# A transformer layer on eight cores: first loads in order of first use, norm by halves, one output group ahead of LN2's transposes

### Which function is being tuned?

```python
# x: (2, 4096, 4096) fp32; 32 heads of 128; one shared K and V head
n  = layernorm(x)
Q, K, V = n @ Wq.T, n @ Wk.T, n @ Wv.T          # RoPE on Q and K
# windows of 512 keys at a stride of 256:
attn = sigmoid(Q K^T / sqrt(128)); attn /= sum(attn)
out  = attn @ V                                  # overlapping windows blended linearly
x  = x + layernorm(out @ Wo.T)
n2 = layernorm(x)
ffn = n2 @ base_W.T + 2 * sum over top 2 of 8 experts of gate * (n2 @ A_e) @ B_e
x  = x + layernorm(ffn)
```

### What does the change do?

1. The tokens of a tile come in three pieces (2048, 1024, 1024 columns) and not two; the last piece leaves two of the eight `bn_stats` behind it.
2. The normalization of a tile is two ScalarE instructions of 2048 columns; a group of transposes waits for its own half.
3. `wkv` comes in four pieces with a semaphore each. The tokens of tiles 1 and 2 are issued ahead of the `kcs` loads; `kcs` 2 and 3 follow later. `cosT` and `sinS` are issued when tile 4 has landed; the first Q weights wait for the first piece of tile 3 (before: the end of tile 2), the second for the first piece of tile 5 (before: its end).
4. The Q projection ends two attention steps sooner, and the filler matmuls start at step 123 (before: 125) in smaller portions.
5. Of the output projection's last slab the group of tile 6 runs whole ahead of LN2's first transposes (before: half behind them, half in t = 0), tile 7's takes those two places, so weight pieces 38 and 39 are issued in t = 0 (before: t = 1), and the `early` matmuls that read them run in t = 2 to 5 (before: 3 to 6).

```diff
@@ -188,9 +188,9 @@
     s_cs = P.sem("s_cs")
     s_id = P.sem("s_id")
     s_vm = P.sem("s_vm")
-    s_x = [[P.sem(f"s_x{i}{k}") for k in range(2)] for i in range(3)]
+    s_x = [[P.sem(f"s_x{i}{k}") for k in range(3)] for i in range(3)]
     s_kcs = [P.sem(f"s_kcs{i}") for i in range(4)]
-    s_wkv = P.sem("s_wkv")
+    s_wkv = [P.sem(f"s_wkv{i}") for i in range(4)]
     s_wq = [P.sem(f"s_wq{i}") for i in range(4)]
     s_f = P.sem("s_f")
     s_fa = P.sem("s_fa")
@@ -230,17 +230,17 @@
 
 
     ORDER = [2, 3, 4, 5, 6, 7, 8, 9, 0, 1, 10, 11]
-    xap_tok, t1_tok, krp_tok, x_half = {}, {}, {}, {}
+    xap_tok, xap_half, t1_tok, krp_tok, x_part = {}, {}, {}, {}, {}
+    X_PARTS = [(0, 2048), (2048, 3072), (3072, 4096)]
 
     def load_x(i):
         buf, ext = i % 3, ORDER[i]
-        x_half[i] = []
-        for k in range(2):
-            P.op("sync", lambda e, k=k: e.dma_start(
-                    out=xst[buf][:, 2048 * k:2048 * (k + 1)],
-                    in_=x_ext[ext * 128:(ext + 1) * 128, 2048 * k:2048 * (k + 1)]),
+        x_part[i] = []
+        for k, (c0, c1) in enumerate(X_PARTS):
+            P.op("sync", lambda e, c0=c0, c1=c1: e.dma_start(
+                    out=xst[buf][:, c0:c1], in_=x_ext[ext * 128:(ext + 1) * 128, c0:c1]),
                  waits=([xap_tok[i - 3]] if i >= 3 and k == 0 else []), inc=s_x[buf][k], inc_by=16)
-            x_half[i].append(tok(s_x[buf][k]))
+            x_part[i].append(tok(s_x[buf][k]))
 
     kcs_tok = {}
 
@@ -256,7 +256,7 @@
         buf, q = i % 3, i & 1
         for k in range(8):
             P.op("vector", lambda e, k=k: e.bn_stats(st[:, q, k, :], xst[buf][:, 512 * k:512 * (k + 1)]),
-                 waits=([x_half[i][k // 4]] if k % 4 == 0 else []), inc=(s_f if k == 7 else None))
+                 waits=([x_part[i][{0: 0, 4: 1, 6: 2}[k]]] if k in (0, 4, 6) else []), inc=(s_f if k == 7 else None))
         P.op("vector", lambda e: e.bn_aggr(mv[q], st[:, q, :, :]),
              waits=[tok(s_f)] + ([xap_tok[i - 2]] if i >= 2 else []), inc=s_f)
         P.op("vector", lambda e: e.tensor_scalar(lnv[q], mv[q][:, 1:2], EPS, None, ALU.add),
@@ -272,9 +272,12 @@
              waits=[tok(s_fa)], inc=s_fa)
         P.op("scalar", lambda e: e.activation(out=negmr[q], in_=mv[q][:, 0:1], func=AF.Copy, scale=rstd[q]),
              waits=[tok(s_fa)], inc=s_fa)
-        P.op("scalar", lambda e: e.activation(out=xn[q][:, :], in_=xst[buf][:, :], func=AF.Identity,
-                                              scale=rstd[q], bias=negmr[q]),
-             waits=[tok(s_fa)] + t1_tok.get(i - 2, []), inc=s_xap)
+        for k in range(2):
+            P.op("scalar", lambda e, k=k: e.activation(
+                    out=xn[q][:, 2048 * k:2048 * (k + 1)], in_=xst[buf][:, 2048 * k:2048 * (k + 1)],
+                    func=AF.Identity, scale=rstd[q], bias=negmr[q]),
+                 waits=([tok(s_fa)] + t1_tok.get(i - 2, [])) if k == 0 else [], inc=s_xap)
+            xap_half[(i, k)] = tok(s_xap)
         xap_tok[i] = tok(s_xap)
 
     def ln1_view(i):
@@ -294,7 +297,7 @@
             dt = 8 * g + k
             P.op("tensor", lambda e, k=k, dt=dt: e.transpose(
                     pb[:, k * 128:(k + 1) * 128], xn[q][:, dt * 128:(dt + 1) * 128], identB[:, :]),
-                 waits=([xap_tok[i], ID_READY] + t1_free[bk]) if k == 0 else [],
+                 waits=([xap_half[(i, g // 2)], ID_READY] + t1_free[bk]) if k == 0 else [],
                  inc=(s_t1 if k == 7 else None))
         t1_tok[i] = [tok(s_t1)]
         src = pb.rearrange("p (a b) -> p a b", a=8)
@@ -323,7 +326,8 @@
         for d in range(d0, d1):
             P.op("tensor", lambda e, d=d: e.matmul(
                     ps[2 + bk][:, 0:256], view(d, d + 1), wkv_s[:, d, :], start=(d == 0), stop=(d == 31)),
-                 waits=([WKV_READY] + ev_tok[i] + kvb_free[bk]) if d == 0 else [],
+                 waits=((ev_tok[i] + kvb_free[bk]) if d == 0 else [])
+                 + ([WKV_READY[d // 8]] if i == 0 and d % 8 == 0 else []),
                  inc=(s_kv if d == 31 else None))
         if d1 == 32:
             kv_tok[i] = tok(s_kv)
@@ -396,7 +400,7 @@
         reg = ps[4 + bk]
         cols = slice(512 * hf, 512 * (hf + 1))
         P.op("vector", lambda e: e.tensor_mul(qm1[:, :], reg, cosT_s[:, cols]),
-             waits=[ready, CS_READY, tok(s_rp)])
+             waits=[ready, cs_ready[0], tok(s_rp)])
         P.op("vector", lambda e: e.tensor_mul(qm2[0:64, :], reg[64:128, :], sinS_s[64:128, cols]))
         P.op("vector", lambda e: e.tensor_mul(qm2[64:128, :], reg[0:64, :], sinS_s[0:64, cols]),
              inc=s_rm)
@@ -406,6 +410,7 @@
         rp_tok[(h, hf)] = tok(s_rp)
 
     pending = []
+    cs_ready = []
 
     q_pos = [0]
     wq_late = []
@@ -434,21 +439,16 @@
 
     use_table(AF.Exp)
     load_x(0)
-    for h4 in range(2):
+    for h4 in range(4):
         P.op("gpsimd", lambda e, h4=h4: e.dma_start(
-                out=wkv_s[:, 16 * h4:16 * (h4 + 1), :],
-                in_=wkv[:, 4096 * h4:4096 * (h4 + 1)].rearrange("p (d c) -> p d c", d=16)),
-             waits=([x_half[0][1]] if h4 == 0 else []), inc=s_wkv, inc_by=16)
-    WKV_READY = tok(s_wkv)
-    P.op("gpsimd", lambda e: e.dma_start(out=cosT_s[:, :], in_=cosT[:, :]), inc=s_cs, inc_by=16)
-    P.op("gpsimd", lambda e: e.dma_start(out=sinS_s[:, :], in_=sinS[:, :]), inc=s_cs, inc_by=16)
-    CS_READY = tok(s_cs)
+                out=wkv_s[:, 8 * h4:8 * (h4 + 1), :],
+                in_=wkv[:, 2048 * h4:2048 * (h4 + 1)].rearrange("p (d c) -> p d c", d=8)),
+             waits=([x_part[0][1]] if h4 == 0 else []), inc=s_wkv[h4], inc_by=16)
+    WKV_READY = [tok(s_wkv[h4]) for h4 in range(4)]
+    load_x(1)
+    load_x(2)
     load_kcs(0)
-    load_x(1)
     load_kcs(1)
-    load_x(2)
-    load_kcs(2)
-    load_kcs(3)
 
     def start_stage(i):
 
@@ -470,10 +470,16 @@
             ln1_apply(i)
             if i + 3 < NTX:
                 load_x(i + 3)
+            if i < 2:
+                load_kcs(i + 2)
         if i == 1:
-            load_wq(0, [x_half[2][1]])
-        if i == 4:
-            load_wq(1, [x_half[5][1]])
+            load_wq(0, [x_part[3][0]])
+            P.op("gpsimd", lambda e: e.dma_start(out=cosT_s[:, :], in_=cosT[:, :]),
+                 waits=[x_part[4][2]], inc=s_cs, inc_by=16)
+            P.op("gpsimd", lambda e: e.dma_start(out=sinS_s[:, :], in_=sinS[:, :]), inc=s_cs, inc_by=16)
+            cs_ready.append(tok(s_cs))
+        if i == 3:
+            load_wq(1, [x_part[5][0]])
         if i == NTX:
             load_wq(4, t1_tok[NTX - 1])
             load_wq(5, t1_tok[NTX - 1])
@@ -737,7 +743,7 @@
     FILL_D = 30
     fill = [(t, d) for lo, hi in ((0, 24), (24, FILL_D)) for t in range(2) for d in range(lo, hi)] \
         + [(2, d) for d in range(24)]
-    FILL_TO = {125: 8, 126: 16, 127: 26, 128: 42, 129: 84}
+    FILL_TO = {123: 8, 124: 16, 125: 24, 126: 32, 127: 40, 128: 56, 129: 84}
     fill_pos = 0
     for k in range(NSTEP + 2):
         if k < NSTEP:
@@ -748,13 +754,14 @@
             sigmoid(k)
         ropes()
         if k < NSTEP:
-            while q_pos[0] < min(8 * len(Q_JOBS), Q_AHEAD + (448 * (k + 1) + 124) // 125):
+            while q_pos[0] < min(8 * len(Q_JOBS), Q_AHEAD + (448 * (k + 1) + 122) // 123):
                 q_next()
         if k in FILL_TO:
             for t, d in fill[fill_pos:FILL_TO[k]]:
                 free = qb_free[t] if t < 2 else ps_sc_free[0]
                 proj_mms(ps[FILL_BANK[t]][:, 0:512], attn_T, t, WO_P[0], d, d + 1,
-                         (free + [ae_tok[4 * FILL_D - 1]]) if d == 0 else [], False, t == 0, False)
+                         (free + [ae_tok[95]]) if d == 0 else [ae_tok[4 * FILL_D - 1]] if d == 24 else [],
+                         False, t == 0, False)
             fill_pos = FILL_TO[k]
         if 1 <= k <= NSTEP:
             attn_v(k - 1)
@@ -952,21 +959,23 @@
     st_a(2)
     for t in range(4, LEAD):
         w_last(t)
+    w6, w6_done = w_split(6, 2)
+    w7, w7_done = w_split(7, 3)
+    w6(0, 32)
+    w6_done()
     st_d(0)
     st_n(2)
     st_add(2, "gpsimd")
     load_xr(4)
+
+    def early(t, d0):
+
+        proj_mms(ps[2 + t][:, 0:512], ln2T, t, BA_P[1], d0, d0 + 8, bank_free[2 + t] if d0 == 16 else [],
+                 False, t == 0, False, first=16)
+
     for g in range(4):
         tr_group(0, g)
-    w6, w6_done = w_split(6, 2)
-    w7, w7_done = w_split(7, 3)
-
-    def early(t, d0):
-
-        proj_mms(ps[2 + t][:, 0:512], ln2T, t, BA_P[1], d0, d0 + 8, bank_free[2 + t] if d0 == 16 else [],
-                 False, t == 0, False, first=16)
-
-    w6(0, 16)
+    w7(0, 16)
     st_c(1)
     st_a(3)
 
@@ -986,12 +995,12 @@
         breg = ps[b][:, 0:512]
         proj_mms(breg, ln2T, t, BA_P[0], 0, 16, bank_free[b] + [t2_tok[t]], t == NT - 1, t == 0, False)
         if t == 0:
-            w6(16, 32)
-            w6_done()
-        elif t == 1:
-            w7(0, 16)
-        elif 3 <= t < 7:
```

(20 more changed lines are left out.)

### What did one profiled run look like?

One profiled execution on the slowest core, in us unless ns is written; L12 is line 12 of the kernel. 1 busy time (PEld: TensorE's weight loads), 2 busy tenths in 40 slices (PEclk: granted clock), 3 DMA queues, 4 the chain that ended last, 5 costly groups with the idle time before them and its releaser, 6 DMA issues.

```text
span 1728.2 us, 29401 instructions; the slowest of 8 cores (1714.8 to 1728.2 us)
## 1 busy us (share of the span) xinstructions
PE 1645.3 (95%) x10600; PEld 937.2 (54%) x10600; DVE 681.3 (39%) x1715; ACT 557.2 (32%) x894; POOL 137.1 (8%) x162
## 2 busy tenths in 40 slices
PE   2699999999999999999999999998989999999996
PEld 2566566666666666654444444467645444444763
DVE  3584466666666666651000100004862000001065
ACT  3664455554545555541000000012432000000154
POOL 0000000000000000000000000003640000000110
PEclk8899999999999999999999999999989999999998
DMA  9983522333222222256555335648776425542689
GB/s 252 273 243 58 90 50 50 55 58 60 51 50 50 50 50 50 50 88 106 83 98 86 52 58 98 98 66 159 171 158 125 69 49 93 101 68 46 138 248 287
DMA packets 31068, 176.59 MB, mean 102 GB/s; under 512 B 4048, under 2 KB 6736, under 8 KB 13136
## 3 DMA queue, kind: packets, MB, share of 16 engines
q0 software_dynamic: 19696, 122.79, 40.5%
q1 hardware_dynamic: 10944, 51.91, 8.9%
q10 hardware_dynamic: 288, 0.01, 0.0%
HBM read 262.88 MB, written 25.17 MB: 167 GB/s over the span
## 4 chain that ended last, share of the span: by engine, by line
PE 88%; DMA 5%; DVE 3%; issue 1%; ACT 1%; POOL 0%; DVEq 0%; SPq 0%; ACTq 0%; POOLq 0%
PE ps_all L685 48%; PE ps_all L386 25%; PE ps_all L545 5%; PE ps_all L522 5%; DMA xst<-x_ext 3%; PE ps_all L324 2%; DMA wslot<-wall 1%; PE ps_all L295 1%; PE ps_all L591 1%; PE ps_all L908 1%; DMA x_scratch<-proj 1%; DVE st L702 1%; DMA wslot<-x_ext 1%; DVE st L258 1%; PE ps_all L862 0%
## 5 line engine op out<-in xcount | busy, mean ns | idle before, releaser
L386 PE MATMUL ps_all<-ln1T,wslot 128*128 128x512 bf16 x2048 | 464.0, 379 | 1.8 <-DVE ln1T L314 1.8
L685 PE MATMUL ps_all<-wslot,ln2T 128*128 128x512 bf16 (+1 forms) x2304 | 458.2, 356 | 7.1 <-DMA wslot<-wall 7.1
L685 PE MATMUL ps_all<-wslot,attn_T 128*128 128x512 bf16 (+1 forms) x2304 | 445.6, 356 | 0.6 <-ACT attn_T L596 0.6
L702 DVE BATCH_NORM_STATS2 st<-proj 128x6 f32<-128x512 bf16 x192 | 126.3, 687 | 659.2 <-ACT proj L694 659.2
L685 PEld LDWEIGHTS ps_all<-wslot,ln2T 128*128 128x128 bf16 x2304 | 224.9, 98 | 220.7 <-issue 9.8
L685 PEld LDWEIGHTS ps_all<-wslot,attn_T 128*128 128x128 bf16 x2304 | 225.8, 98 | 218.5 <-issue 1.9
L386 PEld LDWEIGHTS ps_all<-ln1T,wslot 128*128 128x128 bf16 x2048 | 199.9, 98 | 214.7 <-issue 2.1
L694 ACT ACTIVATE proj<-ps_all 128x512 bf16<-128x512 f32 (+1 forms) x144 | 78.3, 548 | 667.7 <-PE ps_all L685 370.1
L531 ACT ACTIVATE sig<-ps_all 128x1536 bf16<-128x1536 f32 x128 | 185.7, 1451 | 4.3 <-PE ps_all L522 4.3
L596 ACT ACTIVATE attn_T<-ps_all 128x256 bf16<-128x256 bf16 x128 | 49.2, 384 | 228.4 <-PE ps_all L591 228.4
L545 PEld LDWEIGHTS ps_all<-v_aug,sig 128*128 128x128 bf16 x1536 | 99.6, 98 | 34.2 <-issue 6.8
(11 more groups left out here) (80 smaller groups left out, 839.0 us busy)
## 6 DMA issues: line engine op xcount, KB each, us to landing
wslot<-wall POOLq DMA_DIRECT2D x64, 1024.0 KB, 16.2
wslot<-wqp POOLq DMA_DIRECT2D x32, 1024.0 KB, 9.8
xst<-x_ext SPq DMA_DIRECT2D x24, 1024.0 KB, 12.1
out<-oprj SPq DMA_DIRECT2D x22, 512.0 KB, 12.5
wslot<-x_ext POOLq DMA_DIRECT2D x8, 1024.0 KB, 12.3
x_scratch<-proj SPq DMA_DIRECT2D x8, 1024.0 KB, 5.1
x1c<-x_scratch POOLq DMA_DIRECT2D x32, 256.0 KB, 9.4
out<-ost SPq DMA_DIRECT2D x10, 512.0 KB, 12.1
```

What stands on the lines that cost most here:

```text
L386: P.op("tensor", lambda e, d=d: e.matmul(reg, wt[:, d * 128:(d + 1) * 128], ln1T[:, d, 512 * hf:512 * (hf + 1)], start=(d == 0), stop=(d = ...
L685: P.op("tensor", lambda e, rhs=rhs, d=d: e.matmul(reg, lhsT[:, d, t * 128:(t + 1) * 128], rhs, start=(d == first), stop=(end and d == 31)) ...
L702: P.op("vector", lambda e: e.bn_stats(st[:, t, k, :], src), waits=waits, inc=s_lnd)
```

### How long did it take before?

| what | value |
|---|---|
| time, median of three | 1730.24 us |
| profiled execution, its time / span of its slowest core (core 5) | 1729.74 / 1728.2 us |
| PE busy | 1645.3 us (95%) |
| PE waits for `xn` at L295, whole span | 42.0 us in 5 waits, the longest 21.7 |
| PE wait for `wkv_s` at L324 | 4.0 us, once |
| PE waits from 1140 to 1300 us | 4.8 for `proj` (L834), 0.4 for `ln2T`, 7.1 for `wslot` from `wall` |
| DMA, GB/s in the ten-us windows from 0 to 70 us | 190, 302, 222, 271, 291, 280, 277 |
| PE busy in the same windows, of 10 us | 0.00, 0.00, 3.49, 4.71, 4.05, 8.16, 3.97 |
| the same for 70 to 100 us: GB/s; PE busy | 236, 294, 260; 9.17, 10.00, 10.00 |
| wait of PE before the transposes of tile 7 (104.72 us) | 0.34 us, for `xn` |
| median from issue to landing: `xst`, `wslot` from `wall` | 12.1, 16.2 us |

### What was predicted before the run?

TensorE, busy 95% of the span, was taken to set the pace, with loads bounding the first 66 us. Terms of 5 + 2.1 + 0.5 = 7.6 us gave 1722.5 us, range 1713 to 1730.

### What happened to the run time?

Change in run time: -0.36%.

The changed kernel took a median of 1725.67 us against 1730.71 us for the kernel before, 19 runs each. The ratio of the two is 0.9964, with a 95% interval from 0.9955 to 0.9973; that is 6.2 us (4.7 to 7.8) faster, since 0.0036 × 1730.7 = 6.2. (The medians are taken over all runs, the ratio over the undisturbed ones.) The forecast was 7.6 us.

The account below looks back on a forecast made before the run.

Parts of the forecast that it names:

- 5 us for the opening: Opening: tile 3 up to 10 us sooner, of which the transfers take back half; counted as 5 us.
- 2.1 for the start of LN2's phase: Before LN2's transposes: tile 6's group fills about 3.5 us of idle time, the piece 38 wait grows; net 2.1 us.
- 0.5 for attention: End of attention: the filler meets almost no waits and gives about 0.5 us.
- tile 3 comes up to 10 us sooner: Opening: 1.9 MB moved out of its way frees some 7 us; shorter statistics and half-normalization waits give 3.1 us.
- the transfers then take back half: Opening: bytes are only moved and must have come by tile 5 to 7, so 5 us remain.
- 3.5 us for filling the idle time: Before LN2's transposes: TensorE idles 4.82 us; tile 6's group of 32 matmuls fills about 3.5 of it.
- that wait grows to about 8.5 us: LN2's phase: the 7.1 us wait for piece 38 grows to about 8.5; load lands near 1248, first early matmul near 1239.6.
- Almost no waits: End of attention: the filler was said to meet almost no waits, so it gives only about 0.5 us.
- The way to a slower time: First rotation: late cosT and sinS stall in-order VectorE and the next tile's statistics; near 1734 us, chance of slower 0.04.

### Why was the prediction right in its sum and wrong in its terms?

The total was near: 7.6 us forecast, 6.2 (4.7 to 7.8) measured. Its terms were not, and part of the hit is luck. It had 5 us for the opening, 2.1 for the start of LN2's phase and 0.5 for attention. Eight executions were profiled (the two kernels and six variants), and each part of the kernel stands in some of them in its old and in some in its new order. As means over the cores, the opening ends 1.0 us sooner (first scores at 178.2 us in four executions with the old loads, 177.3 in the two with the change's loads as they are), attention is 2.2 us shorter (602.2 us in four, 600.0 in four), and the rest is 2.5 us shorter (944.3 in four, 941.8 in four). The opening was put 4 us too high, and the other two terms together 2.1 too low; the errors partly cancel. With one part alone the kernel was 1.6 us faster for the opening (from 3.5 faster to 0.5 slower), 3.3 for the pacing of attention (0.9 to 5.9) and 2.6 for the LN2 part (5.7 faster to 0.3 slower).

**Main cause of the measured gain.** Some 4.7 of 5.7 us come from the end of attention and from LN2's phase, and only about 1.0 from the reordered loads. The change moved no work off TensorE. In attention it took away waits for a rotation; in LN2's phase it let a weight piece be issued a tile sooner and filled an idle stretch behind which the granted clock had been low. These waits did not depend on the total of bytes; those of the opening did.

**The opening: the mechanism was right, the term was mis-sized.** The prediction said that tile 3 comes up to 10 us sooner and that the transfers then take back half, which leaves 5 us. Tile 3's transposes came 9.8 us sooner (54.7 against 64.5 us). But nearly everything was taken back: tile 5 was 6.2 us sooner, tile 6 1.9, tile 7 0.7, the first scores 0.2 (over all executions 10.5, 6.9, 2.8, 1.5 and 1.0). The 16 DMA engines had little room from 10 us on: their mean share was 0.94 to 1.02 in each window of 10 us from 10 to 90 us before the change, and 0.96 to 1.03 from 10 to 100 us after it. Before, TensorE had caught up with the loads by 80 us (busy 19.96 of 20 us from 80 to 100); after, it stands again for tile 6 (15.64 of 20). With half of the K and V weights not loaded and every instruction of TensorE in place, the packets of GpSimd's queue took 6.3 us less of the engines' time and the first scores came 6.8 us sooner; that shows the loads ahead of tiles 6 and 7 as the bound of the changed kernel. Three smaller losses lie on top.

First, in the same time less is moved. In the first 60 us 14.5 MB a core landed in SBUF, against 15.7 before and 15.3 in the three other executions with the old loads. The 1.05 MB of `cosT` and `sinS`, now issued at 62 us, are missing from it, and only 0.3 MB more on the tokens' queue than in those three came in their place. By 100 us this is nearly made good (26.3 against 26.4 MB). With the tokens back in two pieces 15.1 MB landed in 60 us, and tile 7 and the first scores came 1.5 us sooner than with three pieces (101.3 and 175.8 us); so the pieces, and not the order alone, cost some of the gain.

Second, VectorE takes the statistics of tile 6 ahead of the copy that empties a bank of tile 5, and waited 8.39 us for tile 6 on one core; TensorE stood 4.91 us behind that copy (2.4 as a mean). How much this costs was not measured by itself.

Third, the clock. On the same core the granted clock was 0.66 of full speed between 90 and 100 us, where before it was 1.00, and the next 32 K and V matmuls took 5.19 us instead of 3.65. The two levels are 1.2 and 2.4 GHz, as the Trainium skill has it (TensorE: Matmul & The Clock Gate, section "What's actually happening"), and the trace agrees with a mean between them. Up to the first scores TensorE was busy for 131.9 us as a mean with the new loads and 130.2 with the old, while its idle time fell by 2.6 us: 1.7 us of what the shorter waits gave went into the same work at a lower clock.

**LN2's phase: the size was near, the reason was wrong.** The prediction counted 3.5 us for filling the idle time ahead of the first transposes and took 1.4 off for a longer wait for weight piece 38, which leaves 2.1; the traces show 2.5. The idle time did go: the wait for `proj` fell from 3.9 to 0.2 us as a mean. But with tile 6's group moved ahead and the loads left where they were, the traces show almost no gain: the part behind attention took 944.0 us against 944.4, and the kernel 0.9995 (0.9985 to 1.0005) of before. The piece is issued behind a GpSimd addition, and the additions follow VectorE, not TensorE: they begin 13.2 us apart (1219.17 and 1232.37 us on one core), each released by VectorE's result. TensorE that comes sooner waits longer: as means, 1.8 us more for the piece, 1.5 for a bank and 2.1 for LN2's transposed tokens came in place of the 3.9. What the sooner issue adds is the rest: the pieces are issued 13.5 us sooner after the end of attention (446.0 against 459.5), and TensorE goes on with them 13.4 us sooner (464.5 against 477.9), with 60.5 instead of 49.7 us still to do until the last router matmul. 13.4 less 10.8 is 2.6 us. This is a difference of times read off, and it fits the cause without proving it alone: a kernel with the sooner loads but without the filling was not tried, so how the two share the gain stays open.

Part of these 2.6 us is clock, which the prediction did not have as a term. From the last transpose of attention to the last router matmul TensorE was busy for 516.3 us in the three executions with the old order, 515.7 with tile 6's group alone ahead and 515.0 in the four with the new order; its idle time was 12.3, 12.8 and 11.1 us. The matmuls between these two points are the same, so 1.4 us came from the same work at a higher granted clock, and 1.2 from less idle time.

The step "that wait grows to about 8.5 us" was drawn from a wait of 7.1 us on one core. As a mean the wait for the piece was 5.6 us before and 6.3 after; on single cores of the changed kernel it is 3.3 to 8.7, and on the core that was read 5.7.

**Attention: a row was overlooked.** "Almost no waits" holds for the filler, but the change also ends the Q projection two steps sooner. TensorE's waits for rotated Q, 3.9 us in four waits (between 730 and 760 us on one core), were not counted. All of them are gone with the sooner Q projection, and 2.1 us of waits for the blended output came in their place; that too little TensorE work is left between two steps to cover VectorE's chain there is an explanation that no run tested. With this part alone the stage took 600.2 us against 602.0, and 3.9 less 2.1 is 1.8.

**The way to a slower time** was that `cosT` and `sinS` come too late for the first rotation. It did not come to pass: no core shows a wait of VectorE for them before the first scores. What held VectorE was the tokens of tile 6, ahead of the rotation in its list.

### What carries over to other kernels?

Where the DMA engines are busy almost from the start, loading in order of first use brings the first tiles much sooner and the last one hardly: here 9.8 us for tile 3 and 0.7 for tile 7. What ends such a stage is the last tile that can bind, so count what must have come by then, in time of the DMA engines and not only in bytes: here 1.05 MB landed by a casting load took 6.3 us of it. Before you fill an idle stretch, find the next wait and ask what sets its end: if it is a load that is issued on another engine's schedule, most of the filled time is waited for later, and the issue is what has to move. Compare the busy time of each stage too, and not only the waits: where a wait goes, the same matmuls behind it can run at a higher granted clock. Read the waits of the whole kernel and of all cores; the same wait was 3.3 us on one core and 6.3 as a mean here.

### What did the runs show of the hardware?

Smaller pieces went with a lower rate. With every core loading, 248, 252 and 285 GB/s landed a core in the first three windows of 20 us before the change (243 to 245, 242 to 244 and 277 to 278 in the three other executions with the old loads) and 234, 231 and 260 after it; with the tokens back in two pieces it was 248, 234 and 273. In SBUF a piece of the tokens is 1,024 KB in the two-piece form and 512 KB for the smaller ones; the Trainium skill (DMA: Bandwidth & Descriptors, section "Rules for kernel authors") asks for 1 MiB or more per DMA for the highest bandwidth, and these windows agree, though the order of the loads and the pieces of the K and V weights differ between before and after as well, and only the tokens' pieces were tried apart, in one execution.

A load that casts lands fewer bytes in the same time. From 0 to 60 us the packets of the changed kernel's token queue landed 302 GB/s over their own time, and those of GpSimd's queue, nearly all of them fp32 weights that land as bf16, 162 GB/s (means over the cores; 3.18 MB in 19.6 us). So a dip in GB/s need not be a slow stretch: the DMA share tells more.

The best window of 20 us of any run, 322 GB/s as a mean over the cores between 80 and 100 us with two pieces, stays below the 358 GB/s per core that the Trainium skill gives for a core whose neighbour loads too (HBM Reference, section "Specifications (TRN2)"). Over 10 us a single core did go above it: core 1 landed 369 GB/s from 60 to 70 us before the change.

All eight cores run the same list, and the wait for one weight piece still differs from 3.3 to 8.7 us among them in one execution. The part behind attention, in the same order, took from 942.8 to 946.3 us as a mean over the cores from one execution to the next, which is more than the LN2 part of the change brings; the stretch from attention to the last router matmul, where the change acts, tells the orders apart better.
